# Two constant tiles of a sort, read from a PSUM bank in place of SBUF

**Profiler page.** The page is one execution under the profiler, slowest core; times in us unless marked ns, Lnnn a source line. Parts: engine busy times, 40 slices in busy tenths (PEclk is TensorE's granted clock), DMA queues, the critical chain, the costliest instruction groups (busy, mean ns, idle before and its releaser), DMA issues.

```text
span 5444.4 us, 82206 instructions
## 1 busy us (share of the span) xinstructions
PE 3655.4 (67%) x20638; PEld 3331.5 (61%) x20638; DVE 3586.2 (66%) x8195; ACT 2321.8 (43%) x5545; POOL 2989.6 (55%) x3142
## 2 busy tenths in 40 slices
PE   5798862666416556860688844578885888758886
PEld 3797862555306555650678733478774777757776
DVE  3865543777796555225688857468885788848887
ACT  3011112444324333441566620366663666556664
POOL 0177774777717774000777700077772777547773
PEclk9555556888758778985677766777776777767777
DMA  3233317877503332003666620166663666446663
GB/s 102 72 99 85 89 43 131 226 222 227 148 17 104 105 104 89 0 6 70 143 148 147 147 59 1 45 151 147 147 138 80 146 148 147 103 118 145 148 145 88
DMA packets 716945, 609.76 MB, mean 112 GB/s; under 512 B 471192, under 2 KB 611851, under 8 KB 715760
## 3 DMA queue, kind: packets, MB, share of 16 engines
q0 software_dynamic: 140800, 357.94, 24.8%
q1 hardware_dynamic: 575841, 248.42, 20.4%
HBM read 563.62 MB, written 42.34 MB: 111 GB/s over the span
## 4 chain that ended last, share of the span: by engine, by line
POOL 29%; PE 23%; DVE 16%; issue 16%; ACT 8%; DMA 4%; DVEq 2%; SPq 2%; ACTq 0%; POOLq 0%; PEldq 0%
POOL sb_rows L522 13%; PE bank_low L1988 9%; POOL sorted_edges L487 8%; POOL sb_rows L1873 6%; DVE sb_sums L2087 4%; ACT sb_sel L1920 3%; PE bank_low L1258 3%; PE bank_high L1972 2%; POOL sb_h L1873 2%; PE bank_high L1529 2%; ACT sb_sel L1923 1%; DVE sb_sums L885 1%; PE bank_low L1540 1%; PE bank_high L1988 1%; ACT sb_sums L1931 1%
## 5 line engine op out<-in xcount | busy, mean ns | idle before, releaser
L1873 POOL DMA_INDIRECT sb_rows<-row_table,sb_src_i x1120 | 1061.8, 948 | 1373.8 <-DMA dst_table<-sb_w 1033.5
L1972 PE MATMUL bank_high<-sb_sums 128*128 128x4 f32 x3520 | 549.5, 282 | 250.7 <-ACT sb_sums L1932 176.6
L1873 POOL DMA_INDIRECT sb_h<-row_table,sb_src_i x640 | 606.9, 948 | 195.2 <-issue 188.8
L1972 PEld LDWEIGHTS bank_high<-sb_sums 128*128 128x128 f32 x3520 | 530.8, 233 | 258.0 <-issue 239.7
L2087 DVE TENSOR_TENSOR sb_sums<-sb_sums,bank_low 128x256 f32 x1320 | 555.3, 421 | 190.8 <-PE bank_low L1988 75.3
L1988 PE MATMUL bank_low<-sb_sel,sb_rows 128*128 128x128 f32 x3360 | 602.0, 356 | 98.8 <-ACT sb_sel L1923 72.8
L1988 PEld LDWEIGHTS bank_low<-sb_sel,sb_rows 128*128 128x128 f32 x3360 | 575.4, 267 | 102.1 <-ACT sb_sel L1923 73.0
L522 POOL DMA_INDIRECT sb_rows<-v_table,sb_src_i x440 | 438.7, 997 | 239.8 <-issue 132.9
L1920 ACT ACTIVATE sb_sel<-sb_w 128x128 f32<-128x128 f32 x1760 | 556.3, 387 | 0.0
L522 POOL DMA_INDIRECT sb_rows<-k_table,sb_src_i x440 | 417.4, 949 | 194.1 <-issue 130.9
L487 POOL DMA_INDIRECT sorted_edges<-sb_sums x440 | 448.4, 1019 | 126.3 <-issue 117.1
(11 more groups left out here) (397 smaller groups left out, 7524.8 us busy)
## 6 DMA issues: line engine op xcount, KB each, us to landing
sb_sums<-q_table SPq DMA_DIRECT2D x440, 128.0 KB
sb_sums<-loc_rows SPq DMA_DIRECT2D x440, 128.0 KB
sb_rows<-in_dst_row SPq DMA_DIRECT2D x55, 512.0 KB, 3.8
sb_sums<-dst_table SPq DMA_DIRECT2D x1760, 2.0 KB
sb_edge<-run_flags SPq DMA_DIRECT2D x272, 84.0 KB
sb_rows<-row_table,sb_src_i POOLq DMA_INDIRECT x1120
sb_rows<-in_efT SPq DMA_DIRECT2D x55, 260.0 KB
row_table<-sb_h SPq DMA_DIRECT2D x4, 2843.8 KB
```

Source lines behind the costliest of these rows:

```text
L1873: pool.indirect_dma_start(out=ring_rows(m, t, 1)[:, 0, :], out_offset=None, in_=m.row_table[:, :], in_offset=bass.IndirectOffsetOnAxis(ap= ...
L1972: last = pe.matmul(f.reached[:, g * KF + k - CHUNKS[c][0], :], f.turned[:, g % 3, k, :], f.window[:, g % J, k, :], start=True, stop=True)
```

**Old kernel.**

- time, median of 3 (lowest to highest): 5437.42 us (5435.83 to 5438.79)
- profiled execution: its time, its span: 5446.19 us, 5444.4 us
- PE busy: 3655.4 us (67%)
- DVE busy: 3586.2 us (66%)
- POOL busy: 2989.6 us (55%)
- ACT busy: 2321.8 us (43%)
- chain that ended last, by engine: POOL 29%, PE 23%, DVE 16%, issue 16%, ACT 8%, DMA 4%
- of it POOL `sorted_edges` L487: 8%

**Task.**

```python
def _edge_attention(xn, edge_index, ef, ew, Wq, bq, Wk, bk, Wv, bv, We, be, Wo, bo):
    ...
    src, dst = (edge_index[0], edge_index[1])
    ep = ef @ We + be
    scores = jnp.einsum('ehd,ehd->eh', q[dst], k[src] + ep[:, None, :]) * scale
    scores = scores * ew[:, None]
    m = jax.ops.segment_max(scores, dst, num_segments=n)
    ...
    s = jax.ops.segment_sum(ex, dst, num_segments=n)
    attn = ex / s[dst]
    out = jax.ops.segment_sum(attn[:, :, None] * v[src], dst, num_segments=n)
...
edge_index = jnp.stack([src, dst])
h = jnp.maximum(_layernorm(x, axis=-1), 0.0)
x = x + _L0_gnn_ref(h, edge_attr_64, edge_weight, edge_index, ...)
...
x = x + _L1_gnn_ref(h, edge_index, ...)
...
x = x + _L2_gnn_ref(h, edge_weight, src, dst)
...
x = x + _L3_gnn_ref(h, edge_index, ...)
return x
```

**Modification.** Two slices of 128 columns of PSUM bank 5, which the sort doesn't use otherwise, get names. At the start of the sort DVE copies the row of numbers and the mask there, after it has read the last result of the stage before out of the banks. The digits (L300) then read the row of numbers from PSUM in both passes, and the ranks (L363) the mask. Their other inputs and their outputs stay in SBUF.

```diff
@@ place_sort
     assert at <= SUMS
+    s.iota, s.before = (m.banks[5][:, i * P:(i + 1) * P] for i in range(2))
     s.inputs = m.sem("sort_inputs")
@@ digits_of_group
-        dve.tensor_tensor(one[:, j], m.iota[:, 0:width].unsqueeze(1).to_broadcast([P, K, width]),
+        dve.tensor_tensor(one[:, j], s.iota[:, 0:width].unsqueeze(1).to_broadcast([P, K, width]),
                           digit[:, bass.ds(g * K, K)].unsqueeze(2).to_broadcast([P, K, width]),
                           ALU.is_equal).then_inc(signal, 1)
@@ sort_vector
     dve.wait_ge(s.inputs, 80)
+    done(dve, m.n.out_read, "A", NL - 1)
+    step.mark(dve.tensor_copy(s.iota, m.iota))
+    step.mark(dve.tensor_copy(s.before, m.before))
     step.mark(dve.tensor_copy(m.fields[:, :, 0], s.src0[:, :]))
@@ places
             last = dve.scalar_tensor_tensor(
                 s.junk[:, k * P:(k + 1) * P], s.dst_row[:, j, k * P:(k + 1) * P], s.dst_now[:, j, k:k + 1],
-                m.before, ALU.is_equal, ALU.mult, accum_out=s.rank[:, j, k:k + 1])
+                s.before, ALU.is_equal, ALU.mult, accum_out=s.rank[:, j, k:k + 1])
```

**Predicted.** DVE's digits were taken to bound the sort's first pass, POOL's scatters the second. Of 25 us excess 3 to 4 us stay, copies and wait add 0.7 us: net 21 us less, 5416 us, range 5406 to 5434 us.

**Outcome.** Faster: a run takes 0.53% less time than it did.

| | before | after |
|---|---|---|
| time, median (lowest to highest) | 5437.85 us (5435.83 to 5442.94, 6 runs) | 5408.76 us (5407.05 to 5413.9, 6 runs) |
| profiled execution: its time, its span | 5446.19, 5444.4 us | 5409.91, 5408.1 us |
| DVE busy | 3586.2 us | 3584.5 us |
| POOL busy | 2989.6 us | 2953.8 us |
| start of the last scatter | 838.3 us | 810.3 us |

The ratio of after to before is 0.9947, 95% interval 0.9937 to 0.9957: 29 us faster (23 to 34 us).

The account below looks back on a forecast made before the run.

Parts of the forecast that it names:

- That DVE's time is worth nothing in the second pass: Sort's second pass: POOL sets the pace, only 0.5 us of its 126.3 us idle waits for DVE.
- That the excess of the scatters over their median is the price of two SBUF inputs: Second pass: DVE operations with two SBUF inputs hold POOL at its start, 25 us of excess on the path.
- That the long scatters start in the digits: Second pass: long scatters, up to 1930 ns against a median of 962, start while DVE is in the digits.
- The sum: Whole sort: 25 us of excess, less 3 to 4 us left and about 0.7 us added, net 21 us less.
- What was left standing: Places in the second pass: a few short operations keep two SBUF inputs, so 3 to 4 us of excess stay.
- The 0.7 us: Two copies by DVE and their wait, claimed to add about 0.7 us.
- The other side of the forecast: DVE's second input or SBUF write holds POOL, 25 us stay; first-pass digits 50 ns longer: about 5443 us; slower, chance 0.03.

**Why the prediction was right, and where its size was off.**

The change made the kernel 29 us faster (5437.85 to 5408.76 us; ratio 0.9947, 0.9937 to 0.9957). 5416 us had been forecast, 21 us faster, in a range of 5406 to 5434 us.

**The cause.** The change moved one input of the one-hot digits, and one of the ranks, from SBUF to PSUM. POOL issues the 440 scatters of the sort's second pass back to back and sets its pace. A scatter that begins while DVE runs an operation with two inputs in SBUF is held until near that operation's end. The one-hot digits (a pair of 1.21 and 0.36 us per group, both inputs in SBUF) caught 58 of the scatters and cost them 21.0 us. With one input in PSUM they hold nothing: the scatters fell from 448.4 to 423.5 us busy, and the last one starts 28.0 us earlier, although DVE's own operations are as long as before (1210 and 1207 ns).

**That DVE's time is worth nothing in the second pass: it agrees, but no run tests it alone.** The prediction read it from POOL's idle time, nearly all of it its own issue time (117.1 of 126.3 us). No run made DVE faster or slower by much: its busy time over the program changed by 1.7 us, POOL's by 35.8 us. So the gain can't be DVE's.

**That the excess of the scatters over their median is the price of two SBUF inputs: right, and shown from both sides.** The same copies placed in SBUF gave no gain (ratio 0.9998, 0.9988 to 1.0007). With the digit values in PSUM and the row of numbers left in SBUF 19 us came back, and the scatters took the same 428.0 us as with the row of numbers in PSUM. So it is neither the constants nor which operand, and the write to SBUF alone doesn't do it. Whether it is needed beside the two inputs stays open, for the digits' output lay in SBUF in every run.

The Trainium skill, page "SBUF — State Buffer", section "Who interferes with whom", says that a DVE instruction with two SBUF inputs contends with a GpSimd instruction that reads SBUF, because its second input comes through a read interface that the two engines share. By that rule the trace agrees: a scatter reads its places from SBUF, and those that began 0.14 to 1.03 us into the digits were let go 1.07 to 1.11 us after the digits' start. The same section says that `tensor_tensor` had not been seen to stall DMAs; here it did, by up to 0.97 us (1930 against 962 ns), and the measurement decides.

**That the long scatters start in the digits: right. How the gain divides, the prediction didn't say.** It named digits and ranks together as the two largest kinds. The digits alone in PSUM gave 21 us (5416.91 us, ratio 0.9962), the mask alone 4 us or nothing (5433.84 us, ratio 0.9992, 0.9982 to 1.0001). A rank lasts 0.35 us, so a scatter that meets one has little left to wait for: in the kernel before, one that began there lost at most 0.10 us.

**The sum: 8 us too small.** The prediction took 25 us of excess (448.4 us less 440 times the median of 0.962), left 3 to 4 us of it standing, and took off 0.7 us for the two new copies of DVE. The excess was read right: 24.9 us went from the scatters. Some 1.8 us of these went because all of POOL's DMAs were a few ns shorter in the profiled execution after, which leaves 23.1 us.

- What was left standing was too large. The scatters after stand only 2.0 us above 440 times their own median of 0.958 us.
- A term was missing. POOL has another instruction on the same path, the 56 small copies of the places, which read SBUF too. They fell from 15.9 to 12.0 us, and 2.9 us of that were on the path; 1.05 us are the copy just ahead of the first scatter, 1.25 us before and 0.20 after.
- The 0.7 us, for which no row had stood, doesn't show. The two new copies take 0.58 us together, and the first digits begin at 142.94 us in both profiled executions.

With 2.0 us left, 2.9 us for the small copies and nothing for the new ones, the forecast would have been 26 us. The last 3 us lie inside the interval of the measurement, 23 to 34 us; where they come from isn't known.

**The other side of the forecast** (a slower PSUM read, 50 ns for each digit operation of the first pass) didn't happen: 3 ns less for the large one, 1 ns less for the small.

**What to carry to other kernels.**

When POOL issues DMAs back to back and sets the pace, compare its instructions' mean with their median: a tail of long ones is a sign that something holds them, and the timeline shows whether a DVE operation covers their start. What an operation of DVE cost POOL here went by how long it ran with both inputs in SBUF, not by how often it came: 110 operations of 1.21 us and 110 of 0.36 us cost 21 us, 440 of 0.35 us some 3 to 5 us. One input moved to a free PSUM bank cost DVE nothing (1210 and 1207 ns) and freed POOL. Count all of POOL's instructions on that path, the small ones too.

**What the runs showed of the hardware.**

The hold falls on the start of a scatter only. In the kernel before, 33 scatters were under way when the large digit operation began, and none took more than 0.99 us. Seven more began 0.01 to 0.04 us after the digits. They weren't held either, and took their 0.96 us while the digits ran over them. With the mask alone in PSUM, one that began 0.06 us after them was held, and took 1.98 us. A small copy of POOL was held even at 0.02 us (1.25 us, against 0.20 us after). The scatters of before that began 0.14 to 1.03 us into the digits came out 1.07 to 1.11 us after the digits began, 0.10 to 0.13 us before the 1.21 us operation ended by the profile.

The profiled execution of before took 5446.19 us, 8 us over the median of its kernel, and all of POOL's DMAs were 2 to 4 ns longer in it than in the execution after: median scatter 962 against 958 ns, median gather 949 against 946 ns. The one with the copies in SBUF looks the same (5444.44 us, 962 and 949 ns, 8 us over its median of 5436.2), while the mask alone has 958 and 946 ns at 5435.15 us, near its own. So of the 36 us between the two profiled spans, the 7 us beyond the 29 us of the medians go with this pace: POOL's DMAs outside the sort, which the change doesn't touch, were 7.0 us shorter in sum (35.8 less 24.9 less 3.9). Of the 24.9 us of the scatters, 1.8 us (440 times 4 ns) belong to it. Where the pace comes from is open.
